# Pool waits for the landing of each four scatters of token rows before it sends the next four

**Profiler page.** How to read it: one execution, slowest core, us unless ns; L and a number is a source line. 1 busy time by engine, 2 the same in 40 slices (tenths; PEclk the granted TensorE clock), 3 DMA queues, 4 the chain that set the end, 5 groups by cost and what they waited for, 6 DMA issues and landing times.

```text
span 591.1 us, 11617 instructions
## 1 busy us (share of the span) xinstructions
PE 458.4 (78%) x3088; PEld 350.1 (59%) x3089; DVE 343.4 (58%) x1022; ACT 207.4 (35%) x610; POOL 371.0 (63%) x324
## 2 busy tenths in 40 slices
PE   2997988678688584767629999999999989999404
PEld 2895656456455462423318778768778768778203
DVE  5974789887776854751215555556555545555126
ACT  3452556344332430100004544434434444444200
POOL 6470000076766767677744888888888888878810
PEclk9997799688765858787879999999999999999755
DMA  6329313063346228269635878888888888874065
GB/s 209 94 90 330 135 45 120 1 230 110 87 125 207 80 68 295 77 181 247 163 107 119 144 141 137 141 143 142 140 144 139 142 132 141 141 133 88 2 234 210
DMA packets 64792, 82.94 MB, mean 140 GB/s; under 512 B 14272, under 2 KB 53824, under 8 KB 64756
## 3 DMA queue, kind: packets, MB, share of 16 engines
q1 hardware_dynamic: 37556, 54.51, 31.3%
q0 software_dynamic: 27200, 27.98, 27.4%
HBM read 42.67 MB, written 43.93 MB: 146 GB/s over the span
## 4 chain that ended last, share of the span: by engine, by line
POOL 28%; issue 25%; PE 19%; DMA 13%; DVE 12%; ACT 1%; POOLq 1%; SPq 0%; DVEq 0%; ACTq 0%
POOL slots L363 21%; DMA sums<-ysb,tin 10%; PE ps L1044 6%; POOL sums L383 5%; PE ps L1058 3%; PE ps L805 2%; DVE rden L615 2%; PE ps L1035 2%; DMA fin<-sums 2%; DVE prob L589 2%; POOL rstd L358 1%; DVE nm L580 1%; DVE xn L537 1%; DMA cst<-consts 1%; PE ps L1052 1%
## 5 line engine op out<-in xcount | busy, mean ns | idle before, releaser
L383 POOL DMA_INDIRECT sums<-ysb,tin x132 | 204.9, 1552 | 55.1 <-issue 32.9
L363 POOL DMA_INDIRECT slots<-xr,dest x128 | 127.3, 994 | 54.8 <-issue 36.8
L1044 PE MATMUL ps<-w_all,hts 128*128 x528 | 137.9, 384 | 8.1 <-DVE act_t L760 4.5
L1044 PEld LDWEIGHTS ps<-w_all,hts 128*128 128x128 f32 x528 | 99.9, 191 | 25.9 <-issue 12.5
L751 DVE COPY hts<-ps 128x256 f32<-128x256 f32 x132 | 56.1, 425 | 79.7 <-PE ps L1035 77.8
L502 ACT ACTIVATE ysb<-ps 128x256 f32<-128x256 f32 x132 | 50.6, 384 | 107.5 <-DMA sums<-ysb,tin 101.1
L1058 PE MATMUL ps<-w_all,ats 128*128 x264 | 84.4, 403 | 0.0
L1035 PE MATMUL ps<-cst,tin 128*128 128x128 f32 x264 | 51.5, 278 | 12.5 <-DMA tin<-slots 10.6
L760 DVE SCALAR_TENSOR_TENSOR act_t<-opened_t,tin,ps 128x128 f32<-128x128 f32 x132 | 45.9, 348 | 20.9 <-DVE opened_t L755 20.8
L1035 PEld LDWEIGHTS ps<-cst,tin 128*128 128x128 f32 x264 | 36.5, 143 | 29.5 <-issue 17.3
L923 PE MATMUL ps<-wo,ot 128*100 128x256 f32 x64 | 24.9, 529 | 35.1 <-DVE ot L617 35.1
(11 more groups left out here) (155 smaller groups left out, 662.4 us busy)
## 6 DMA issues: line engine op xcount, KB each, us to landing
tin<-slots SPq DMA_DIRECT2D x132, 144.5 KB, 2.6
w_all<-w_exp SPq DMA_DIRECT2D x3, 2304.0 KB
fin<-sums SPq DMA_DIRECT2D x12, 400.0 KB
slots<-pad SPq DMA_DIRECT2D x33, 144.5 KB, 5.0
sums<-pad SPq DMA_DIRECT2D x2, 1664.0 KB, 8.4
w_all<-w_exp SPq DMA_DIRECT2D x1, 2688.0 KB
sums<-ysb,tin POOLq DMA_INDIRECT x132, 3.9
slots<-xr,dest POOLq DMA_INDIRECT x128, 3.7
```

The source lines that it names most:

```text
L363: pool.indirect_dma_start(slots[:], bass.IndirectOffsetOnAxis(ap=dest[:, B % XR, r:r + 1], axis=0), xr[:, B % XR, :], None).then_inc(rows_ ...
L383: pool.indirect_dma_start(sums[j % NSUM][:], bass.IndirectOffsetOnAxis(ap=tin[:, j % RING, ID:ID + 1].bitcast(U32), axis=0), ysb[:, j % YR ...
L1044: last = t.matmul(ps[:, 2 + s % 2, 0:2 * FI].rearrange("p (t n) -> p t n", t=2), hts[:, s % 2, k, :], w[:, k], start=(k == 0), stop=(k == ...
```

**Timings so far.**

- time, median of 3 runs (lowest to highest): 593.19 us (591.08 to 595.71)
- the profiled execution: its own time, its span: 592.98 us, 591.1 us
- busy: PE, DVE, ACT, POOL: 458.4, 343.4, 207.4, 371.0 us
- scatters of rows, L363: 128 from 117.5 to 302.2 us, 0.99 us each
- accumulating scatters, L383: 132 from 316.9 us on, 1.55 us each

**Reference program.**

```python
x = x + xattn(layernorm(x), ctx, ctx, Wq, bq, Wk, bk, Wv, bv, Wo, bo)     # 16 heads of 16
h = layernorm(x).reshape(-1, 256)                                         # 1600 tokens
scores = sigmoid(h @ gate_w.T)
sc = scores + gate_bias
group_scores = top_k(sc.reshape(-1, 8, 4), 2)[0].sum(-1)
masked = where(group of e is one of the best 4 groups, sc, 0)
tki = top_k(masked, 8)[1]
tkw = take(scores, tki); tkw = tkw / (tkw.sum(-1) + 1e-20) * 2.5
combine = (one_hot(tki, 32) * tkw[..., None]).sum(1)
g = silu(einsum('th,eih->tei', h, w_gate)); u = einsum('th,eih->tei', h, w_up)
routed = einsum('tei,ehi->th', g * u * combine[:, :, None], w_down)
shared = (silu(h @ sh_gate.T) * (h @ sh_up.T)) @ sh_down.T
x = x + (routed + shared).reshape(x.shape)
```

**Modification.** In `rows_to_experts` Pool now waits in two places. Before the fifth scatter of a batch it waits until the first four of that batch have landed. Before the first scatter of a batch (except batch 0) it waits until all eight of the batch before have landed. The scatters themselves, their order and their data are as before, and so is the wait on `dest` ahead of them.

```diff
             def rows_to_experts(B):
+
                 pool.wait_ge(dest_ready, B // 2 + 1)
                 for r in range(TOPK):
+                    if r == TOPK // 2:
+                        pool.wait_ge(rows_out[B % XR], 16 * (TOPK * (B // XR) + TOPK // 2))
+                    if r == 0 and B:
+                        pool.wait_ge(rows_out[(B - 1) % XR], 16 * TOPK * ((B - 1) // XR + 1))
                     pool.indirect_dma_start(slots[:], bass.IndirectOffsetOnAxis(ap=dest[:, B % XR, r:r + 1], axis=0),
                                             xr[:, B % XR, :], None).then_inc(rows_out[B % XR], 16)
```

**Predicted.** Pool was taken to bound the kernel from 117 to 302 us. Waits add 21 us (middle, batches 0 to 9), 7 (odd borders), 14 and 12 (batches 10 to 15): 593.2 + 54 = 647 us, 8 times in 10 between 635 and 660.

**After the run.** The kernel now needs 12.7% more time.

The changed kernel takes 668.26 us (664.19 to 671.76), the kernel before 593.21 us beside it: a ratio of 1.127 (95% interval 1.124 to 1.131), 75 us more. The profiled execution took 673.58 us, with a span of 671.7 us.

A forecast was written before the change was run, and what follows sets the result against it.

The forecast's parts named there:

- Pool bounds the stage, so added waits come out at the end in full: From 117 to 302 us Pool's scatters bound the kernel; longer waits move `rstd`, destinations, last scatter and expert stage.
- A quiet wait in the middle of a batch adds 1.8 us: Before the fifth scatter, in quiet stretches: landing of 2.8 us plus some 0.3 us replaces a 1.30 us step, adding 1.8.
- The waits ahead of even batches cost nothing: Before an even batch in batches 0 to 9, scatters already stand 4.7 us apart for the destinations: nothing added.
- A landing beside a weight load takes 3.7 us: Batches 0 to 9: such a step adds 2.7 us; ten middle waits add about 2.1 us each, 21 us.
- The waits ahead of odd batches add 1.2 to 2 us each: Before batches 1, 3, 5, 7 and 9, scatters stand 1.9 us apart; the waits add 7 us in all.
- The last six batches add 26 us: Batches 10 to 15, 11 waits: about 8 quiet ones add 14 us, 3 beside the pad writes 12 us.
- the discount for a shorter queue of scatters: Batches 10 to 15, beside pad writes: fewer scatters queue behind one another, so 4 us rather than 5.5 for each wait.
- The expert stage keeps its length: The expert stage should keep its length, as its scatters are not touched.
- The rival, that a scatter's 0.99 us is partly a wait for room: Queue crowded: each of 128 scatters falls by 0.45 us, 58 us back, ending at 589 us; within 1% was given 0.02.

**Why the forecast had the way right and the size too small.**

The forecast was 54 us more (647 us, between 635 and 660); the kernel took 75 us more, 668.3 against 593.2 us.

The main cause of the outcome: at 26 of the 31 new waits Pool stands still until the transfer that it has just sent has landed. Pool was already the engine that set the pace of this stage, so each of these stops moves everything behind it. With nothing else on the DMA engines during the scatters the same waits cost 53 us; the other 22 us are landings made longer by other transfers. The steps between two scatters that hold a wait grew by 75.4 us, the time from the first to the last scatter by 75.3 us (184.7 to 260.0), and the median by 75 us. It is the emptied queue that costs and not the limit: with at most four transfers under way in a sliding window, each scatter waiting for the one four before it, the kernel took 601.0 us against 591.5.

Point by point, where a quiet landing is one with no other transfer beside it:

- **Pool bounds the stage, so added waits come out at the end in full.** Right. `rstd`, which VectorE needs for the next destinations, stands behind Pool's scatters, and the sum on Pool (75.3 us) is that of the kernel (75 us).
- **A quiet wait in the middle of a batch adds 1.8 us** (a landing of 2.8 us and 0.3 us to start again, in place of a step of 1.29 us). Right: such steps went from 1.29 to 3.12 us. By the Trainium skill, page "DMA: Bandwidth & Descriptors", section "Anatomy of one DMA — SWDGE (gpsimd) path", a transfer costs about 2 us, most of it until the write is confirmed, plus its bytes at 436 GB/s; for the 115,600 bytes of a scatter that is an estimate of 2.3 us. The measured 2.8 us is somewhat longer and decides.
- **The waits ahead of even batches cost nothing**, since Pool stands there for the destinations anyway. Right: 0.0 us for five waits.
- **A landing beside a weight load takes 3.7 us, so the ten middle waits of batches 0 to 9 add 21 us.** This is the step that failed most: they added 33.0 us. Three beside weight loads added 14.8 us, three beside stores of `x_all`, which the forecast doesn't name at all, 10.4 us, and the other four 7.7 us. The 3.7 us was the median of 16 scatters over 25 us, of which the load filled only some 10 us. Cut to the 4 us from 170 to 174, the trace of the kernel before has a median of 6.7 us, and 6.2 us for the next 4 us. In the changed kernel the middle waits beside the last two loads took 7.0 and 7.6 us from scatter to scatter, and those beside the two stores that followed 5.3 and 5.2 us. With the weight loads, stores and pad writes moved behind the scatters, the longest waited landing was 4.6 us and the waits cost 53.0 us in place of 75; the ten middle waits then added 21.1 us (that this is the forecast's 21 us is chance, as its 21 us was for a crowded stretch).
- **The waits ahead of odd batches add 1.2 to 2 us each, 7 us in all.** Too small: 10.4 us. One landing beside a weight load added 3.2 us, the other four waits 1.8 us each where 1.2 was the quiet price. Pool starts 0.84 us after the landing there and not 0.3 us, because two waits stand ahead of that scatter. With the two in the other order it started 0.32 us after the landing.
- **The last six batches add 26 us** (8 quiet waits, 14 us, and 3 beside the pad writes, 12 us). Too small: 32.0 us. Eight quiet ones added 16.2 us, three of them with the late start at a border. Only two fell beside the pad writes, and they added 12.5 us, 6.3 us each and not 4: the discount for a shorter queue of scatters wasn't there, the waited landings took 6.7 and 7.3 us. The last one added 3.2 us, with a landing of 3.7 us beside one packet of the queue that the profile calls `q8 instruction`.
- **The expert stage keeps its length.** Right within some us: from the last scatter to the end it took 288.9 us before, and 289 to 294 us with the waits in place, all or in part; the granted clock of that part was 0.92 with and without the change.
- **The rival, that a scatter's 0.99 us is partly a wait for room and would shrink to 0.54 us.** Wrong: 988 ns before and after.

By kind of miss, batches 0 to 9 had 15 us too little and batches 10 to 15 had 6 us too little. Most of it is the crowded landing, about 5 us the late start at the borders. That the way was right is no luck, as the mechanism is the one forecast; the size hung on which waits fall beside which transfers.

**What to carry to other kernels.**

A wait for the newest transfer costs its whole landing, at the landing time of that very moment; price it with the landing in a narrow window around the other traffic, never with a median over a stretch that mixes quiet and crowded times. List every transfer of the stretch, the small stores too. If the number of transfers under way must be limited, wait for the one that many sends ago: here the same limit of four cost 9.5 us that way and 75 us as a drain. Look first whether the engine that issues is the one that sets the pace, because then nothing hides such a wait.

**What the runs showed of the hardware.**

- Where two waits stand ahead of one indirect DMA of Pool, the one written last appears in the trace as an instruction of its own, and the DMA starts 0.84 us behind it; a landing or destination caught by the other starts it after 0.29 to 0.34 us. This held with both orders. The Trainium skill, page "Perfetto Trace Analysis", section "Identifying Dependency Chains", says that an instruction that waits on several engines may have semaphore instructions (EventSemaphore) with the additional conditions put ahead of it; the `POOLq` lines of these traces agree, and the 0.84 us is their price here.
- The landing of a scatter of 115,600 bytes took 2.8 us in quiet stretches. Where weight loads of 2.3 to 2.7 MB or pad writes took over 70% of the time of the DMA engines meanwhile, it took 5.3 to 7.7 us, also with no more than four scatters under way. With most of a store of 400 KB in it, it took 3.2 to 6.1 us. Pool's own 0.99 us for one scatter was the same in all of these.
- With no transfer of SyncE under way, a waited landing took 2.79 to 2.85 us, or 3.0 to 4.6 us when one packet of some 0.02 MB of the queue `q8 instruction` moved during it (six landings in three kernels). Packets of `q14 instruction` did nothing of the kind: 2.83 and 2.80 us. That the packet is the cause is not shown.
